# Softmax loop of an 8-core kernel: one piece of the values in each step instead of two in every second step

## The diff under test

In the first three groups of a loop, one piece of the values is issued in each step from step 8 to 31, behind both shifted scores and the raw scores of that step. Before, both pieces of a tile stood in every second step (9, 11, ... 31), the first ahead of the raw scores and of the second shifted scores. The last group's values stay where they were, in steps 33 to 36. The filler matmuls end one step earlier.

```diff
-    VALUES_AT = tuple(8 * g + 9 + 2 * i for g in range(NG - 1) for i in range(NT)) + \
-        tuple(8 * NG + 1 + i for i in range(NT))
+    FIRST_VALUES = 8
+    LAST_VALUES = tuple(STEPS + 1 + i for i in range(NT))
...
-            for t in range(2, VALUES_AT[-1] + 1):
-                first_pieces, low_scores = t in VALUES_AT, SHIFTED_LAG <= t < STEPS + SHIFTED_LAG
+            for t in range(2, LAST_VALUES[-1] + 1):
+                low_scores = SHIFTED_LAG <= t < STEPS + SHIFTED_LAG
                 if low_scores:
                     scores_shifted(t - SHIFTED_LAG, 0)
-                if low_scores and t > STEPS:
-                    scores_shifted(t - SHIFTED_LAG, 1)
-                if first_pieces:
-                    values(VALUES_AT.index(t) // NT, VALUES_AT.index(t) % NT, 0)
                 if t + AHEAD < STEPS:
                     scores_for_max(t + AHEAD)
-                if low_scores and t <= STEPS:
+                if low_scores:
                     scores_shifted(t - SHIFTED_LAG, 1)
-                if first_pieces:
-                    values(VALUES_AT.index(t) // NT, VALUES_AT.index(t) % NT, 1)
+                if FIRST_VALUES <= t < STEPS:
+                    g, piece = divmod(t - FIRST_VALUES, 2 * NT)
+                    values(g, piece // 2, piece % 2)
+                if t in LAST_VALUES:
+                    values(NG - 1, LAST_VALUES.index(t), 0)
+                    values(NG - 1, LAST_VALUES.index(t), 1)
                 if t == SHIFTED_LAG:
                     pe.wait_ge(v_done.sem, v_done.at())
-                if SHIFTED_LAG <= t < VALUES_AT[0]:
+                if SHIFTED_LAG <= t < FIRST_VALUES:
                     keep_busy(2, av[:, :])
```

## The program it belongs to

```python
h = _layernorm(x, ln1_g, ln1_b)
q = (h @ Wq).reshape(Bb, Ss, H, Dh)
k = (h @ Wk).reshape(Bb, Ss, H, Dh)
v = (h @ Wv).reshape(Bb, Ss, H, Dh)
scores = jnp.einsum('bqhd,bkhd->bhqk', q, k) / jnp.sqrt(jnp.float32(Dh))
attn = jax.nn.softmax(scores, axis=-1)
ctx = jnp.einsum('bhqk,bkhd->bqhd', attn, v).reshape(Bb, Ss, Dd)
x = x + ctx @ Wo
```

## Where the time went without the edit

| | |
|---|---|
| time, median of 3 | 317.14 us (316.35 to 317.41) |
| the profiled execution's own time | 316.48 us |
| its span | 314.5 us (slowest core; cores 310.0 to 314.5 us) |
| PE, DVE, ACT, POOL busy | 285.4, 211.1, 206.8, 96.9 us |
| VectorE maxima (L1079), 64 of them | 75.0 us, 1219 ns each |
| ScalarE exponentials (L1165), 128 of them | 67.0 us, 606 ns each |
| TensorE values (L1314 to s_av, leaving out the last group's second pieces) | 35.7 us |

### One profiled run, no edit

The page is one execution under the profiler, slowest core; times in us unless marked ns, Lnnn a source line. Parts: engine busy times, 40 slices in busy tenths (PEclk is TensorE's granted clock), DMA queues, the critical chain, the costliest instruction groups (busy, mean ns, idle before and its releaser), DMA issues. The chain is left out here.

```text
span 314.5 us, 6708 instructions; the slowest of 8 cores (310.0 to 314.5 us)
## 1 busy us (share of the span) xinstructions
PE 285.4 (91%) x2643; PEld 161.3 (51%) x2682; DVE 211.1 (67%) x493; ACT 206.8 (66%) x379; POOL 96.9 (31%) x145
## 2 busy tenths in 40 slices
PE   5899987889889999999989998789898998999996
PEld 3637654333323454777785655333233354577775
DVE  6695775798895064976576454499898225697555
ACT  2186124598898657998934012469898963999890
POOL 6136326899982012122112040501010001022211
PEclk9999979999999999999999699999999999999999
DMA  4319900000000000000000000000000000000001
GB/s 119 42 34 237 272 25 2 2 0 2 0 3 0 2 2 1 2 0 2 2 0 3 0 2 4 0 0 2 2 1 2 0 3 0 2 0 2 3 2 33
DMA packets 11666, 6.39 MB, mean 20 GB/s; under 512 B 3146, under 2 KB 10612, under 8 KB 11636
## 3 DMA queue, kind: packets, MB, share of 16 engines
q1 hardware_dynamic: 11636, 5.97, 7.5%
HBM read 5.70 MB, written 0.26 MB: 19 GB/s over the span
## 5 line engine op out<-in xcount | busy, mean ns | idle before, releaser
L1079 DVE TENSOR_REDUCE s_mx<-s_raw 128x2 f32<-128x1024 f32 x64 | 75.0, 1219 | 8.6 <-PE s_raw L1261 8.4
L1165 ACT ACTIVATE s_prob<-s_low 128x512 f32<-128x512 f32 x128 | 67.0, 606 | 5.6 <-PE s_low L1294 5.1
L1605 ACT ACTIVATE e_h_hi<-e_hid,m_b 128x512 bf16<-128x512 f32 x64 | 49.0, 766 | 7.4 <-PE e_hid L1633 6.3
L1509 DVE TENSOR_TENSOR e_h_lo<-e_h_full,e_h_hi 128x512 bf16<-128x512 f32 x50 | 34.0, 691 | 26.2 <-ACT e_h_full L1614 25.9
L1614 ACT ACTIVATE e_h_full<-e_hid,m_b 128x512 f32<-128x512 f32 x64 | 49.1, 768 | 0.0
L1648 PE MATMUL e_yps<-m_w_hi,e_h_hi 128*128 128x128 bf16 x232 | 41.6, 219 | 0.3
L1650 PE MATMUL e_yps<-m_w_hi,e_h_lo 128*128 128x128 bf16 x232 | 41.5, 219 | 0.0
L1649 PE MATMUL e_yps<-m_w_lo,e_h_hi 128*128 128x128 bf16 x232 | 41.5, 219 | 0.0
L1294 PE MATMUL s_low<-s_q,s_k 32*128 32x512 bf16 x128 | 34.9, 383 | 3.6 <-ACT s_q L1155 3.4
L1693 POOL TENSOR_TENSOR e_h_lo<-e_h_full,e_h_hi 128x512 bf16<-128x512 f32 x14 | 16.2, 1157 | 70.1 <-ACT e_h_full L1614 70.1
L1314 PE MATMUL s_av<-s_prob,m_v_wide 128*32 128x256 f32 x448 | 35.7, 390 | 1.1 <-ACT s_av_s L1170 1.1
(11 more groups left out here) (379 smaller groups left out, 534.6 us busy)
## 6 DMA issues: line engine op xcount, KB each, us to landing
w_raw<-in_L_ffn_W SPq DMA_DIRECT2D x16, 256.0 KB, 6.2
m_x<-in_L_attn_x SPq DMA_DIRECT2D x1, 256.0 KB, 3.0
mx_phases<-in_L_attn_pos_phases SPq DMA_DIRECT2D x1, 256.0 KB, 3.7
out_x<-m_x SPq DMA_DIRECT2D x1, 256.0 KB, 2.3
m_w_g<-in_L_attn_Wg SPq DMA_DIRECT2D x1, 128.0 KB, 3.1
mx_w_raw<-in_L_ffn_weight SPq DMA_DIRECT2D x1, 64.0 KB, 2.9
m_w_pv<-in_L_attn_Wpv SPq DMA_DIRECT2D x1, 64.0 KB, 3.2
m_w_mk<-in_L_attn_Wk SPq DMA_DIRECT2D x1, 64.0 KB, 3.1
```

The lines of the kernel that those rows point to most:

```text
L1079: dve.tensor_reduce(mx[:, i, h:h + 2], raw[raw_turn(m) % 2][:, :, :], AX.X, ALU.max, negate=True)\
L1165: act.activation(prob[:, prob_slot(g, i) + first + place, :], low[low_turn(m, place) % 3][:, :], ACT.Exp)\
L1509: dve.tensor_tensor(h_lo[:, e % SETS, c, :], h_full[:, c, :], h_hi[:, e % SETS, c, :], ALU.subtract)\
L1605: act.activation(h_hi[:, e % SETS, c, :], hid[n % 4][:, :], ACT.Gelu_apprx_tanh, bias=m.b1[:, e, c:c + 1])
```

## Forecast, written ahead of the run

ScalarE was taken to set the pace of the softmax loops; 0.45 of 0.8 us of its gaps per group, over six groups, gives 2.7 us, hence 314.4 us, range 311.6 to 317.6.

## On the chip

Run time went down by 2.3%.

The kernel after takes 309.46 us (median, 308.81 to 309.63) against 316.75 us for the kernel before beside it: ratio 0.9767, 95% interval 0.9744 to 0.9791. On the chip that ran four of the experiments, many executions were slowed by tens of us on some cores; of those kernels only undisturbed executions are quoted, so one to three times each.

The account below looks back on a forecast made before the run.

Parts of the forecast that it names:

- ScalarE sets the pace of a group: In each softmax loop's eight-step group, ScalarE has 10.3 us of work in 11.08, so about 0.8 us is not its work.
- The list of waits of 222 to 258 us as that of one loop: In one softmax loop, 2.3 + 1.4 us of idle ScalarE was put down to TensorE's scores and shifts.
- The gaps behind a piece that stands between scores go: In every second step a piece delayed the second scores, idling ScalarE 0.19 us; such gaps were expected to go.
- Equal gain of 0.45 us in six groups: Over both loops, 0.45 of the 0.8 us per group returns in six groups, 2.7 us; each loop's tail is unchanged.
- The new wait at the turn of a group: First piece idles TensorE some 1.1 us, just covered by two score banks; otherwise VectorE starves, giving 319 us; slower 0.18.
- The change acts on the two loops: The change was taken to act on the two softmax loops, with no instruction added; the whole 2.7 us came from them.

## Review

### Why the prediction was right in direction and wrong in size

The forecast was 314.4 us, 2.7 us faster, from filling 0.45 us of ScalarE's gaps in each of six groups; 309.46 us was measured. The main cause of the 7.3 us is in two parts. The two loops are 2.1 and 2.5 us shorter (45.56 us each before, 43.47 and 43.03 after), as ScalarE stopped waiting for TensorE in most places. And the code between them, not edited, lost a stretch of about 7 us at TensorE's lower clock, 1.2 GHz, worth 3.1 us on a core that has it and about 2.2 us in the metric (316.75 us with it, 314.52 in the one execution of 18 without; the new kernel with 2.4 us of filler behind its first loop took 314.5 us in the middle of nine executions with it, 311.92 in the one without). The sum of measured steps: 316.75, less the stretch 314.5; with the new first loop alone 312.3; with both 309.5. The loops' 4.6 and the stretch's 2.2 make 6.8 us of the 7.3; the other 0.5 is not explained, and the 314.5 is a single execution. The direction was thus right by the forecast mechanism: the loops alone would have given about 312.1 us (an estimate, 316.75 less 4.6), inside the range of 311.6 to 317.6. But the loops' own gain, 4.6, was also well over the 2.7.

- *ScalarE sets the pace of a group, 10.3 us of work in 11.08.* Right engine, wrong size. The 0.53 us per exponential came from eight in a row that still held waits too short to be listed, and 0.60 us per copy counts an overlap with its neighbour. After the change eight take 4.09 us, and a group takes 10.34 us with two listed gaps of 0.22, so the work is about 9.9 us and the gap was 1.2 us, not 0.8. The four gaps listed in the old group, 0.30, 0.22, 0.32 and 0.19 us, already made 1.03.
- *The list of waits of 222 to 258 us as that of one loop, 2.3 + 1.4 us.* The loop begins at 211.15 us. Two more waits of ScalarE, 0.30 and 0.48 us, lie before 222, in the part of the loop that gained most.
- *The gaps behind a piece that stands between scores go.* They did: three scores now start within 0.1 us behind each piece.
- *Each part by itself.* Not considered. With both pieces moved behind the scores but still in one step, a loop took 46.35 us; with one piece in each step but ahead of the raw scores, 46.53 us; with both changes 43.0 to 43.5 (45.56 before). Two pieces in a row hold back the shift (ScalarE waits 0.55 us for it), one piece in the middle lets through one score at a time and starves VectorE by 0.94 us at the turn of a group. The gain came only with the two together: three scores issued ahead of one piece.
- *Equal gain of 0.45 us in six groups.* Unequal. From the second shift's copy to the first copy of values, the second loop went from 13.42 us to 11.76: 1.66 us. The middle group, from that copy to the next, gave 0.74, the third 0.13, the tail none. ScalarE's listed idle time in the three went from 1.39 to 0, from 1.03 to 0.44 and from 1.04 to 0.92 us: the first part has no turn of a group in it, and nothing was left there. Its largest wait, 0.48 us, had stood at step 9 behind two pieces and the shift, which this timeline of the kernel before shows:

```profile
218.61 0.64 PE L1314 MATMUL s_av<-s_prob,m_v_wide 128*32 128x256 f32 x8
...
219.50 0.64 PE L1314 MATMUL s_av<-s_prob,m_v_wide 128*32 128x256 f32 x8
...
220.07 0.39 PE L1279 MATMUL s_low<-s_q,m_ident_bf 128*128 128x512 bf16 x1
...
220.72 0.60 ACT L1155 ACTIVATE s_q<-s_low 128x512 bf16<-128x512 f32 x1 [0.48 <-PE s_low L1281]
```

  In the first loop that first part gave 1.2 us only. There the shift came to wait for GpSimd, which worked on weights until about 72.6 us and split the maxima only behind that (weight load of the shift, then ScalarE, first loop, after; at the next shift ScalarE waits 0.34):

```profile
73.22 0.10 PEld L1279 LDWEIGHTS s_low<-s_q,m_ident_bf 128*128 128x128 bf16 x1 [0.56 <-POOL m_m_split L1036]
```

```profile
73.88 0.60 ACT L1155 ACTIVATE s_q<-s_low 128x512 bf16<-128x512 f32 x1 [0.19 <-PE s_low L1281]
```

  The third group gave little, and the trace shows a new gap in it (second loop, after): three fillers of step 30 now stand behind a piece, and ScalarE waits 0.48 us. No run moved the fillers, so that they cost this is not shown.

```profile
241.14 0.64 PE L1314 MATMUL s_av<-s_prob,m_v_wide 128*32 128x256 f32 x8
...
241.71 0.82 PE L1331 MATMUL s_raw<-m_sel_q,m_ident_bf 128*128 128x512 bf16 x3
242.47 0.39 PE L1294 MATMUL s_low<-s_q,s_k 32*128 32x512 bf16 x2
...
242.95 1.08 ACT L1165 ACTIVATE s_prob<-s_low 128x512 f32<-128x512 f32 x2 [0.48 <-PE s_low L1294]
```

- *The new wait at the turn of a group, 1.1 us of TensorE, is just covered by scores already queued; if not, VectorE starves by 0.5 us a group and the time is 319 us.* It is nearly covered. TensorE's piece waits 0.68 us for the copy, VectorE idles 0.35 and ScalarE 0.22, and the group is still 0.74 us shorter:

```profile
223.41 0.64 PE L1314 MATMUL s_av<-s_prob,m_v_wide 128*32 128x256 f32 x8 [0.68 <-ACT s_av_s L1170]
...
224.45 1.23 DVE L1079 TENSOR_REDUCE s_mx<-s_raw 128x2 f32<-128x1024 f32 x1 [0.35 <-PE s_raw L1261]
224.46 1.09 ACT L1165 ACTIVATE s_prob<-s_low 128x512 f32<-128x512 f32 x2 [0.22 <-PE s_low L1294]
```

- *The change acts on the two loops*, so the time outside them stays. This is the step that failed outright: a change between the loops was put at nothing, without a reason, and it was 3.1 us on the slowest core (101.5 us between the loops before, 98.4 after). The profile before gave the sign: a granted clock of 0.6 in one slice between the loops, and three cores at 314 us with mean clock 0.984 beside five at 310 with 0.994. The metric is the slowest core, so the stretch was nearly always in it. With the new schedule in the first loop only, it was on none of 24 cores (312.3 us); in the second loop only, it was there (313.81 us). With the new loops and 2.4 us of filler behind the first, it was back (314.44 us). So it hangs on when the first loop lets the rest of the program start, not on whether the loop is the old or the new one. The fillers are themselves work of TensorE; a delay without them was not tried.

What stays open is which start brings it. By how much later the first loop's end, with filler, lies than before: at 0, +0.3 (-2.1 + 2.4) and +2.4 us it came; at -2.1, +0.8 and +1.0 us it did not (the last two, the kernels with one half of the change, on 8 and 16 cores only, and in a further execution of the first of the two one core shows a mean clock of 0.989). That is neither an earliest nor a latest time, and within one kernel it falls on some cores only. The Trainium skill, "TensorE: Matmul & The Clock Gate", "What's actually happening", says that the window in which the clock gate judges activity is free-running and does not reset with the kernel; a stretch that comes and goes with the shift is what a phase between program and gate would give, but no run here shows the window itself.

### What to carry to other kernels

When one in-order engine feeds two others, count what is queued for each consumer when a long operation starts: here one long piece behind three short scores fed both, while two pieces behind them, or one piece among them, cost more than the old order (46.35 and 46.53 us against 45.56). Change order and spacing together before giving up on either. And when the metric is the slowest of several cores, look at the clock of every core first: a stretch at the lower clock far from the edit can come or go with a shift of 1 or 2 us, so time the edited part itself between two of its own rows, and count executions with and without the slow stretch before crediting the edit.

### What the hardware showed beyond what was expected

The clock fell to 1.2 GHz in a phase where TensorE was listed busy: for 4.47 and 5.00 us of the two stretches of 5 us from 165 to 175 us on core 0. Between 164.1 us and the fall, within the slice of 175 to 176 us (granted clock 0.73), its longest listed idle time was 0.93 us, among small f32 matmuls and fillers. Listed busy is not array at work, so this does not say how active it was. The stretch lasted some 7 us there, and cost 3.1 us on each core that had it (101.5 against 98.4 us between the loops), the same in the kernels before and after. How often it came depended on a shift of the program by some 2 us: 59 of 144 cores before, 0 of 32 after, 20 of 80 after with 2.4 us of filler, 34 of 72 before with the same filler.
